# A fused attention and feed-forward block: new engine orders in the head, in the slots and in the tail

## What was changed

PE's first transposes come before the row product and not after it, the matmul that filled a gap is dropped, and the transposes of the mixed input come before the rotary product. ACT and not DVE normalizes the mixed input, with a shift that POOL computes. The vectors are the first load of ACT's queue, and the second half of the first unit is loaded by the other queue. Slots 0 and 1 have orders of their own on all engines. In the slots behind them the linear keys are flipped at the end of the slot before, the transposes of unit u + 2 stand ahead of the output product of slot u, and the second gate is projected before the first. In the last slot each output tile has a bank of its own and is normalized by itself, apart from the first two. The diff, cut:

```diff
@@ sync
+            for h in range(2):
+                half = slice(h * HT, (h + 1) * HT)
+                sp.dma_start(X[0][:, half, :], x_units[0][:, half, :]).then_inc(first_loaded[h], 16)
@@ gpsimd
+            pool.tensor_tensor(shift0[:], minus0[:], rstd[0][:, 0, :], ALU.mult).then_inc(shift0_ready, 1)
...
+            pool.wait_ge(qT_ready, 1)
             steps(0)
-            pool.wait_ge(mix_ready, 2)
+            pool.wait_ge(xa_ready, 2 * NT)
             low_queries(0, step_ready, 1)
+            rstds(2)
+            shifts(2)
             squares(0)
             rotary_inputs(1)
-            steps(1)
-            rstds(2)
-            shifts(2)
             half_ratios(2)
             ratios(2)
+            steps(1)
             residuals(0)
             rests(0)
-            rstds(3)
+            low_queries(1, rest_ready, 1)
...
+                    if u < final:
+                        squares(u)
+                    rstd3s(u - 1)
+                    if u < final:
+                        rotary_inputs(u + 1)
+                        steps(u + 1)
...
@@ vector
+            stats(1, range(0, HT))
             low_part(0)
-            stats(1)
+            stats(1, range(HT, NT))
             variances(1)
...
-            normalize_mixed()
-            normalize(1)
+            transposed_mixed()
+            normalize(1, range(0, HT))
             flip_ratios(1)
-            transposed_mixed()
-            linear_keys(0, (0, 1, 2))
+            linear_keys(0, range(0, 2))
             mix(0)
+            normalize(1, range(HT, NT))
+            linear_keys(0, range(2, P // BLOCK))
+            output_means()
+            stats(2)
+            variances(2)
+            low_part(1)
+            low_kv(0)
+            rescale(1)
+            gate(0)
+            feed_forward(0)
+            flip_ratios(2)
+            mix(1)
+            linear_keys(1)
...
+            dve.wait_ge(rstd3_ready, u)
+            last_variances(0, HT)
+            last_scale(ps[:, 3:5, 0:D], HT)
+            last_variances(HT, HT + 1)
+            last_scale(p_last[HT].unsqueeze(1), 1)
+            last_variances(HT + 1, NT)
...
@@ scalar
-            act.dma_start(X[0][:, HT:NT, :], x_units[0][:, HT:NT, :]).then_inc(first_loaded[1], 16)
             act.dma_start(vec[:], vectors).then_inc(vec_loaded, 16)
...
-            act.wait_ge(row_ready, 1)
-            value_biases(0)
+            normalize_mixed(range(0, HT))
             act.wait_ge(pbias_ready, 1)
             silu_qk(0)
-            silu_gate(0)
+            normalize_mixed(range(HT, NT))
+            act.wait_ge(row_ready, 1)
+            value_biases(0, 0)
+            value_biases(0, 1)
+            silu_gate(0, 0)
             move_heads(0)
+            silu_gate(0, 1)
             high_queries(0)
+            silu_values(0)
+            copy_queries(0)
+            scores_relu(0)
+            scores_square(0)
+            halve_values()
+            high_part(1)
+            high_kv(0)
+            keys_relu(0)
+            sigmoid(0)
...
@@ tensor
             warm_up()
             column_products()
-            row_product()
             pe.wait_ge(ident_loaded, 16)
             transposes(0)
+            row_product()
             add_row_bias()
-            keep_warm(1, (6,))
             pe.wait_ge(w_split, 2)
             project_qk(0)
             project_gate(0)
+            transposes_mixed()
             rotary_heads(0)
-            transposes_mixed()
             project_values(0)
+            scores(0)
+            mix_keys(0)
+            receptance(0)
+            transposes(1)
+            keys_by_values(0)
+            quadratic(0)
+            project_qk(1)
+            project_gate(1)
+            linear(0)
+            mark_output()
+            mix_values(0)
+            rotary_heads(1)
+            project_output(0)
+            project_values(1)
+            for u in range(1, units):
                 scores(u)
-                if u + 1 < units:
-                    transposes(u + 1)
                 mix_keys(u)
+                if u == 1:
+                    transposes(2)
                 receptance(u)
...
                 linear(u)
                 mix_values(u)
+                if 1 < u < units - 2:
+                    transposes(u + 2)
                 project_output(u)
+                if u == 1:
+                    transposes(3)
```

More of the change, by code:

```diff
@@ L97, in block_kernel @@
         xlo = sb("xlo", [P, UNIT], F32R)
+        shift0 = sb("first_shift", [P, NT])
         xn0 = sb("xn0", [P, NT, D])
@@ L151, in block_kernel @@
         p_column, p_row = ps[:, 7, 0:EC + 1], ps[:, 2, E:2 * E]
-        p_last = [p_o, p_k]
+        p_last = [ps[:, b, 0:D] for b in (3, 4, 6, 2)]
         def p_xa(n):
@@ L198, in block_kernel, with gate_order @@
             sem("o1_ready"), sem("y_ready"))
+        def gate_order(n):
+            return range(EC) if n == 0 else range(EC - 1, -1, -1)
         def wait_input(eng, n):
@@ L394, in _ @@
                                ).then_inc(rstd_ready, 1)
+            pool.wait_ge(rstd_ready, 1)
+            pool.wait_ge(minus0_ready, 1)
+            pool.tensor_tensor(shift0[:], minus0[:], rstd[0][:, 0, :], ALU.mult).then_inc(shift0_ready, 1)
             pool.wait_ge(cst_loaded, 16)
@@ L434, in _ @@
-                residuals(u)
+                if u == 1:
+                    rstd3s(0)
+                    squares(1)
+                    rstds(3)
+                    shifts(3)
+                    half_ratios(3)
+                    ratios(3)
+                    rotary_inputs(2)
+                    steps(2)
+                    residuals(1)
+                    rstds(4)
+                else:
+                    if u + 2 < units:
+                        shifts(u + 2)
+                        half_ratios(u + 2)
+                        ratios(u + 2)
+                    if u < final:
+                        squares(u)
+                    rstd3s(u - 1)
+                    if u < final:
+                        rotary_inputs(u + 1)
+                        steps(u + 1)
+                    else:
+                        squares(u)
+                    residuals(u)
+                    if u + 3 < units:
+                        rstds(u + 3)
@@ L435, in _ @@
                 if u + 1 < units:
                     rests(u)
[L438 to L441, removed]
+                    low_queries(u + 1, rest_ready, u + 1)
+            pool.wait_ge(ffn_ready, units)
+            pool.wait_ge(xb_ready, units)
+            pool.wait_ge(y_ready, NT * final)
+            pool.tensor_tensor(rest[:, 0:HT * D], ffn[:, 0:HT * D],
+                               xb[:, 0:HT, :].rearrange("p t d -> p (t d)"), ALU.add).then_inc(rest_ready, 1)
@@ L442, in _ @@
+            for i, (first, end) in enumerate(((0, HT), (HT, HT + 1), (HT + 1, NT))):
+                pool.wait_ge(var3_ready, final + i + 1)
+                pool.tensor_tensor(rstd3[:, first:end], var3[:, first:end], mhalf[:, 0, first:end], ALU.pow
                                    ).then_inc(rstd3_ready, 1)
@@ L445, in _, with stats @@
         def _(dve):
-            def stats(n):
+            def stats(n, tiles=range(NT)):
                 wait_input(dve, n)
-                for t in range(NT):
+                for t in tiles:
                     dve.bn_stats(st[:, t, :], X[n % NX][:, t, :]).then_inc(stats_ready, 1)
@@ L484, in variances, with normalize @@
                                       ).then_inc(minus_ready, 1)
-            def normalize(n):
+            def normalize(n, tiles=range(NT)):
                 if n:
@@ L494, in normalize @@
                                       rstd[n][:, 1, t:t + 1], ALU.subtract, ALU.mult).then_inc(xa_ready, 1)
[L496 to L500, removed]
             def transposed_mixed():
@@ L504, in transposed_mixed @@
                 dve.wait_ge(setup_pool, 5 + NB)
-                dve.tensor_copy(xnT[:, :, 1:SEQ + 1], p_r.rearrange("p (b n) -> p b n", b=NB)
+                dve.tensor_copy(xnT[:, :, 1:SEQ + 1], p_o.rearrange("p (b n) -> p b n", b=NB)
                                 ).then_inc(xnT_ready, 1)
@@ L540, in mix, with linear_keys @@
                                          ).then_inc(mix_ready, 1)
[L542 to L547, removed]
+            def linear_keys(u, blocks=range(P // BLOCK)):
+                dve.wait_ge(heads_done, u + 1)
+                if u:
+                    dve.wait_ge(kv_done, u)
                 by_token = p_heads[3 * QK:P, :].rearrange("p (t q j) -> p q t j", q=P // BLOCK, j=BLOCK)
-                for q4 in quarters:
+                for q4 in blocks:
                     dve.transpose(lk[q4 * BLOCK:(q4 + 1) * BLOCK, :, :], by_token[:, q4, :, :]
@@ new lines, in _ @@
+            linear_keys(0, range(2, P // BLOCK))
[12 more added lines that the diff above has]
+                if u == 1:
+                    out_stats(0)
+                    out_scale(0)
+                    stats(3)
```

(250 more changed lines are left out.)

55 lines of the change are left out of this document (13 added, 42 removed).

## The computation

```python
xn = layernorm(x)
# attention: gated, quadratic within groups of 64 tokens, linear over a sequence
a = ln(xn, ln1_w, ln1_b)
qk = silu(a @ Wqk.T + bqk); v = silu(a @ Wv.T + bv); gate = silu(a @ Wg.T + bg)
qq, lq, kk, lk = rope(qk * gamma[i] + beta[i])        # i = 0..3
att = relu(qq @ kk.T / 64 + bias) ** 2                # in groups of 64
o = gate * (att @ v + lq @ (lk.T @ v) / 256)
o = ln(o @ Wo.T + bo, ln2_w, ln2_b)
# feed-forward: mixes each token with the one before it
xr = mu_r * xn + (1 - mu_r) * prev(xn); xk = mu_k * xn + (1 - mu_k) * prev(xn)
f = sigmoid(xr @ Wr.T) * (relu(xk @ Wk.T) ** 2 @ Wv2.T)
out = x + o + f
```

## Baseline

| what | value |
|---|---|
| median of 3 runs | 125.13 us |
| profiled execution, its time | 124.87 us |
| its span | 123.1 us |
| busy: PE, DVE, ACT, POOL | 114.3, 102.5, 95.8, 86.3 us |
| PE busy from 6 to 12, 12 to 18, 18 to 24, 24 to 30 us | 5.63, 4.90, 6.00, 6.00 us |
| PE busy from 30 to 36, 36 to 42, 42 to 48 us | 5.40, 5.48, 6.00 us |
| PE busy from 60 to 76 and from 76 to 92 us | 16.00, 16.00 us |
| PE busy from 116 us to the end at 123.10 | 2.11 us |
| chain that ended last, by engine | PE 69%, DVE 15%, issue 5%, DMA 4% |
| granted clock of PE | 1.00 up to 116 us, then 0.82 |

### Profiler output for the unedited kernel

One profiled execution on the slowest core, in us unless ns is written; L12 is line 12 of the kernel. 1 busy time (PEld: TensorE's weight loads), 2 busy tenths in 40 slices (PEclk: granted clock), 3 DMA queues, 4 the chain that ended last, 5 costly groups with the idle time before them and its releaser, 6 DMA issues.

```text
span 123.1 us, 3014 instructions
## 1 busy us (share of the span) xinstructions
PE 114.3 (93%) x933; PEld 93.3 (76%) x933; DVE 102.5 (83%) x357; ACT 95.8 (78%) x210; POOL 86.3 (70%) x101
## 2 busy tenths in 40 slices
PE   6998969999898999999999999999999999999930
PEld 2555856897696977897888978897889778988930
DVE  0878899999999699969999799969976998688681
ACT  0657967989899688997899779979898887867540
POOL 5566548699997778796969698868954675459140
PEclk9999999999999999999999999999999999999995
DMA  3953521003331311223032303210212003000203
GB/s 118 280 113 127 169 77 38 21 0 87 108 115 35 112 45 48 67 82 110 0 107 87 110 3 107 64 41 11 80 35 83 21 0 107 5 21 18 70 3 88
DMA packets 12546, 8.65 MB, mean 70 GB/s; under 512 B 2193, under 2 KB 10898, under 8 KB 12530
## 3 DMA queue, kind: packets, MB, share of 16 engines
q1 hardware_dynamic: 11008, 7.26, 20.2%
q10 hardware_dynamic: 1522, 1.20, 3.7%
HBM read 5.36 MB, written 2.11 MB: 61 GB/s over the span
## 4 chain that ended last, share of the span: by engine, by line
PE 69%; DVE 15%; issue 5%; DMA 4%; POOL 2%; ACT 1%; SPq 1%; DVEq 0%; POOLq 0%
PE ps L1104 11%; PE ps L1068 9%; PE ps L1091 4%; PE ps L1037 4%; PE ps L1047 4%; PE ps L931 4%; PE ps L975 4%; PE ps L1004 3%; PE ps L1029 3%; PE ps L971 3%; PE ps L978 3%; PE ps L976 3%; PE ps L1059 3%; DVE st L449 3%; DMA Q<-ratio_rows 3%
## 5 line engine op out<-in xcount | busy, mean ns | idle before, releaser
L307 POOL TENSOR_TENSOR rstd<-var,mhalf 128x8 f32<-128x8 f32 x7 | 14.5, 2070 | 5.6 <-DVE var L478 5.6
L1104 PE MATMUL ps<-wo,gated 128*128 128x128 f32 x128 | 16.2, 279 | 0.5 <-DVE gated L572 0.5
L1068 PEld LDWEIGHTS ps<-a,v 128*128 128x128 f32 x128 | 15.5, 192 | 0.8 <-issue 0.2
L1104 PEld LDWEIGHTS ps<-wo,gated 128*128 128x128 f32 x128 | 14.9, 191 | 1.2 <-issue 0.7
L1068 PE MATMUL ps<-a,v 128*128 128x128 f32 x128 | 15.7, 276 | 0.0
L572 DVE TENSOR_TENSOR gated<-ps,g 128x256 f32<-128x256 f32 x32 | 11.3, 416 | 2.8 <-PE ps L1081 2.7
L781 ACT ACTIVATE v<-ps 128x512 f32<-128x512 f32 x16 | 9.3, 592 | 5.2 <-PE ps L1016 4.5
L364 POOL TENSOR_TENSOR xb<-X,row 128x512 f32<-128x512 f32 x8 | 10.2, 1273 | 2.6 <-DVE xr L538 2.6
L385 POOL TENSOR_TENSOR rstd<-var,mhalf 128x4 f32<-128x4 f32 x7 | 7.1, 1019 | 6.8 <-DVE var L593 6.8
L378 POOL TENSOR_TENSOR rest<-ffn,xb 128x512 f32<-128x512 f32 x7 | 9.0, 1279 | 3.8 <-DVE ffn L580 3.1
L355 POOL TENSOR_TENSOR lqs<-qb,lqs 32x512 fp32r<-32x512 f32 x8 | 10.1, 1264 | 2.1 <-DVE xr L538 1.5
(11 more groups left out here) (110 smaller groups left out, 320.2 us busy)
## 6 DMA issues: line engine op xcount, KB each, us to landing
X<-in_x SPq DMA_DIRECT2D x7, 256.0 KB, 3.9
Q<-ratio_rows SPq DMA_DIRECT2D x7, 256.0 KB, 3.1
out_y<-Y SPq DMA_DIRECT2D x7, 256.0 KB, 2.2
lqs<-lqs ACTq DMA_DIRECT2D x8, 64.0 KB, 2.1
ratio_rows<-qT SPq DMA_DIRECT2D x28, 0.5 KB
kvs<-kvs SPq DMA_DIRECT2D x7, 64.0 KB, 2.0
w<-in_weights SPq DMA_DIRECT2D x1, 320.0 KB, 9.5
w<-in_weights SPq DMA_DIRECT2D x1, 288.0 KB, 3.0
```

The costliest lines, as they stand in the source:

```text
L307: pool.tensor_tensor(rstd[n % 2][:], var[n % 2][:], mhalf[:], ALU.pow).then_inc(rstd_ready, 1)
L1068: pe.matmul(p_att[:, c, tile(t)], v[:, t, c * P:(c + 1) * P], a2[:, t, :], start=(t == 0), stop=False, skip_group_check=True)
L1104: last = pe.matmul(banks[h][:, tile(t)], gated[:, c, tile(t)], wo[:, c, :], start=False, stop=(c == EC - 1), skip_group_check=True)
```

## A guess before measuring

PE's work was taken to bound slots 2 to 6, leaving gains in head, slots 0 and 1, and tail: 1.3 + 0.3 + 0.6 = 2.2 us off 125.13, so 122.9 us, range 121.0 to 125.1.

## Measured

The kernel now needs 2.4% more time.

The change made the kernel slower: 128.59 us (127.32 to 129.17, 4 runs) against 125.25 us, a ratio of 1.0239 with a 95% interval of 1.0173 to 1.0304. Times are medians of all executions; some executions of single kernels fell into a second, slower state at a lower clock, and the ratios leave these out. The span of the profiled execution grew from 123.1 to 126.8 us.

What follows compares the result with a forecast made beforehand.

Steps and rivals of the forecast that it cites:

- The waits to be won back: Slots 0 and 1: PE's waits for xk, linear keys and gated values, 2.2 us in all, give 1.3 us back.
- 1.6 us for the head and slots 0 and 1: Head, slots 0 and 1: 1.3 us from PE's waits and 0.3 us from the first transposes.
- serial engine of slot 0: Slot 0: ACT takes over work, so only 1.3 us of 2.2 us of waits are expected back.
- The 0.3 us of the first transposes: Head: transposes ahead of the row product gain about 0.5 us; 0.3 counted, as DVE's weight split stands before xlo.
- The 0.6 us of the tail: Tail: POOL's last power by single tiles with banks of their own, so the end comes some 0.6 us earlier.
- The way named to the other side: Slot u+2's transposes ahead of slot u's output product: PE waits 0.9 us in four slots, 3.6 us lost, 126.5 us.
- slots 2 to 6 can't get shorter: Slots 2 to 6: no order of ACT, POOL or DVE shortens them, as the change keeps their PE work.

Runs made afterwards that it cites:

- the five altered kernels: Changed kernel with: low part first, 127.23 us; POOL waiting for the mix, 125.94; both, 126.81; nine idle matmuls, 127.35; POOL waiting plus square behind power, 124.96.

## Review

### Why the prediction was wrong

**The main cause.** Forecast were 122.9 us, measured 128.59. The new orders put operations of DVE beside large operations of POOL, and DVE stood until POOL was done. In slot 1, DVE's two mixing operations ran beside two additions of POOL and took 1.74 and 1.77 us instead of 0.75; the low part of unit 2 came 2.1 us late, PE stood for 2.13 us and then ran part of the way at the lower clock, and slot 1 took 17.7 us instead of 14.5. Holding POOL's additions back until the mixing was done, and changing nothing else, took the kernel from 128.59 to 125.94 us. In slots 2 and 6, which were longer by 0.7 and 0.6 us, POOL's square in the same way held a small operation of DVE, 0.95 and 1.01 us instead of 0.17; with the square moved behind POOL's power, so that this collision was gone as well, the kernel took 124.96 us, against 125.56 us for the kernel before, run beside it.

The kernel before had such a collision too: in slots 5 and 6 DVE's first mixing operation took 1.44 and 1.55 us beside POOL's rotary input. There PE stayed busy all the time (13.00 of 13.00 us from 84 to 97 and from 97 to 110 us), and nothing was lost by it. The change put the collision where PE was waiting for what DVE made next.

The Trainium skill (SBUF — State Buffer, Who interferes with whom) says that an operation of DVE with two inputs in SBUF, beside one of GpSimd (POOL here) that reads SBUF, or an operation of DVE in a mode that uses both of its ports, contends with it for a common pair of ports: whichever starts first keeps it for the whole instruction and the other stands. By that rule the two mixing operations (xk and xr), which read step and xnT, stand behind POOL's additions; the trace agrees with 1.74 and 1.77 us beside them and 0.75 us without. Beside POOL's power of 128x8 numbers it does not agree, as xr began while the power ran and took 0.74 us; there the measurement decides.

**The waits to be won back, 1.3 of 2.2 us.** The prediction counted on half of three waits of PE, for xk (1.1 us), the linear keys (0.6) and the gated values (0.5). All three are gone: PE reached the first product with xk 1.1 us earlier, and slot 0 took 13.47 us as before. Part of that is a shift, since the transposes of unit 1, 0.6 us of PE, now come behind that product and slot 1 holds those of units 2 and 3. With the collisions away slot 1 took 14.7 us, the 14.5 of before with 0.6 us more of PE's work in it and a new wait of 0.6 us for the rotary input, so there too the old waits were won back. In all, PE then began slot 2 0.9 us earlier than before the change (43.50 instead of 44.41 us, one execution each), where the prediction counted 1.6 us for the head and slots 0 and 1; the new wait of 0.6 us is most of what is missing.

**The step that failed.** The prediction's sum has no term for new waits: it weighed the new orders by ACT alone, "since ACT takes over work and becomes the serial engine of slot 0". It took the durations of DVE's operations as fixed and asked only what waits go away, not what POOL does at the same moment and which new wait comes. The new one of 2.1 us in slot 1 and the clock behind it, worth 1.2 us (with idle matmuls in place of PE's wait the kernel took 127.35 us), are larger than all that was won.

**The 0.3 us of the first transposes.** They were to gain by going ahead of the row product; they began at 6.81 us instead of 6.85, and at 7.08 to 7.46 us in the five altered kernels, whose head is the same. What stands ahead of them in both orders came later: the column products began at 6.14 us instead of 5.58 (6.49 to 6.67 us in those five), behind idle matmuls that ended at 6.03 instead of 5.75 us (6.65 to 6.88). Behind the transposes stood another delay: the statistics of unit 1 had been put ahead of the first low part, and waited for their input. The timeline of the changed kernel in the head, and one line of the kernel before:

```profile
6.81 0.64 PE L1082 MATMUL ps<-cst,xa 128*128 128x128 f32 x4
...
8.40 0.49 DVE L481 BATCH_NORM_STATS2 st<-X 128x6 f32<-128x128 f32 x2 [0.61 <-DMA X<-in_x]
...
8.80 0.67 DVE L545 TENSOR_TENSOR xlo<-ps,xhi 128x512 fp32r<-128x512 f32 x1
...
9.53 0.50 PE L1089 MATMUL ps<-xlo,whi 128*128 128x512 f32 x1 [0.36 <-DVE xlo L545]
```

```profile
8.92 0.50 PE L978 MATMUL ps<-xlo,whi 128*128 128x512 f32 x1
```

The first product with a low part began at 9.53 us (9.35 to 9.65 in the five altered kernels); before the change it began at 8.92. That term has the wrong sign. How much of it is the late start of PE and how much the statistics stays open: no run changed either, and in the kernel with the low part of unit 2 moved forward and POOL's additions held back the statistics waited for nothing, and the product still began at 9.64 us.

**The 0.6 us of the tail.** From the last output product to the end the kernel took 6.5 us (120.27 to 126.8) instead of 7.0 (116.12 to 123.1), so the tail with single tiles is 0.5 us shorter, close to the forecast. But slot 7 in front of it lost more than that: from its product with xk to its first output product it took 6.83 us instead of 6.16. The timeline of the changed kernel in slot 7:

```profile
116.09 1.13 DVE L628 SCALAR_TENSOR_TENSOR Y<-ps,rstd,rest 128x128 f32<-128x128 f32 x4 [0.68 <-POOL rstd L394]
...
117.25 1.25 DVE L585 SCALAR_TENSOR_TENSOR kvs<-ps,kvs 32x128 fp32r<-32x128 f32 x4
...
118.75 0.71 PE L1193 MATMUL ps<-lqs,kvs 96*128 96x256 f32 x4 [0.74 <-DVE kvs L585]
```

DVE writes the output of unit 6 first, for which POOL's power was late, then the low part of the key-value product, and PE stands 0.74 us for it. This was read from the trace and not tried by a run.

**The way named to the other side.** The prediction named the transposes ahead of the output product, behind ACT's normalizations, as the strongest way to be slower. No wait of PE for them is in the trace. That slots 2 to 6 can't get shorter, being bound by PE, held; that they could get longer by a late DVE was left out.

### What to carry to other kernels

When an order changes, lay the new neighbours of DVE and POOL side by side: a large two-input operation of POOL beside an operation of DVE that needs the same port adds up to its own length to DVE, and the profile books that as DVE's busy time, not as a wait. In these traces such a collision cost nothing where PE had other work (slots 5 and 6 before the change), and it delayed PE by about its own length where PE waited for DVE's next result (slot 1 after it). An order that looks arbitrary may be what keeps them apart: before the change POOL's power of 2.15 us ran while DVE mixed, and its additions came behind both. And a loss on one engine can reach PE by several ways, so remove the delay itself before reordering what follows it.

### What the runs showed of the hardware

In these traces it depended on POOL's operation whether DVE was held. The timeline of the changed kernel at the end of slot 1:

```profile
43.13 0.74 DVE L560 SCALAR_TENSOR_TENSOR xk<-step,vec,xnT 128x512 f32<-128x512 f32 x1
43.23 2.15 POOL L316 TENSOR_TENSOR rstd<-var,mhalf 128x8 f32<-128x8 f32 x1 [3.33 <-DVE var L511]
...
43.80 0.74 DVE L565 SCALAR_TENSOR_TENSOR xr<-step,vec,xnT 128x512 f32<-128x512 f32 x1
```

Beside POOL's power of 128x8 numbers xk and xr took 0.74 us each, and xr began while the power ran; the power was longer for it, 2.15 us against 1.64 in slot 1, where neither stood beside it. POOL's additions and its square of 128x512 numbers held DVE nearly to their end; beside the square even a TENSOR_SCALAR of 128x4 numbers took 1.01 instead of 0.17 us.

One stand of PE of 2.13 us was followed by the clock of 1.2 GHz, and one of 1.57 us (in the kernel with the low part first) was not. Nor did the fall come in every execution of the changed kernel: in one of four the mean granted clock was 1.000. The Trainium skill (TensorE: Matmul & The Clock Gate, What's actually happening) gives two states of the clock, 1.2 and 2.4 GHz; the trace agrees with 0.50 of full speed from 36 to 38 us.
